# Where the routed experts' weights are split: stored high and low parts, or raw loads split at the place of use

### What does this kernel compute?

```python
x_flat = x.reshape(N, C)                                  # N = 4096, C = 512
shared_out = jnp.einsum('nh,dh->nd', silu(x_flat @ sw1.T) * (x_flat @ sw3.T), sw2)
...
combine = jnp.sum(gates[:, :, None] * one_hot(topk_idx, 8), axis=1)    # top 2 of 8
H = gelu(jnp.einsum('nd,ehd->enh', x_flat, rw1), approximate=False)    # rw1: 8 x 256 x 512
O = jnp.einsum('enh,edh->end', H, rw2)                                 # rw2: 8 x 512 x 256
routed_out = jnp.einsum('end,ne->nd', O, combine)
out = (shared_out + routed_out) / 3
```

### What was edited?

The 16 parts of the routed experts leave the first stage's list of stored parts (80 parts become 64). The raw weights of an expert are loaded straight from the input into the place of its low part. For experts 0 to 4, ScalarE writes the high part within the last `o_out` of the first stage and VectorE then the low part, in place; for experts 5 to 7 both do so in steps 2 to 7 of the second stage, half an expert a step.

```diff
-    d["rw"] = nc.dram_tensor("mid_rw", [ER, P, 2, 2, HS], FP32, kind="Internal").ap()
+    raw_experts = ins["rw"].rearrange("e p (l n) -> p e l n", l=2)
+    keep["w_raw"] = [nc.alloc_sbuf_tensor_at(f"s2_raw{e}", [P, 2, 2, HS], FP32, offset=at + e * 4 * HS * 4) for e in range(ER)]
...
-        PARTS = [("rw", 0), ("rw", 1)] + [(w, k) for w in ("w1", "w2") for k in range(DC)]
+        PARTS = [(w, k) for w in ("w1", "w2") for k in range(DC)]
...
-            last_rw = (ER - 1) * NPART
-            for n in range(2):
-                sp.wait_ge(S[f"part_out{n}"], 16 * (last_rw // 2 + 1))
             sp.wait_ge(S["gu"], G * HC)
             for e in range(EARLY):
-                row = sp.value_load(keep["order"][0:1, 0, e:e + 1], min_val=0, max_val=ER - 1)
-                sp.dma_start(keep["w"][:, bass.ds(row, 1)].bitcast(FP32),
-                             d["rw"][bass.ds(row, 1)].rearrange("o p l s n -> p o l s n")).then_inc(S[f"rw_in{e}"], 16)
+                sp.dma_start(keep["w_raw"][e][:, :, 1], raw_experts[:, e]).then_inc(S[f"rw_in{e}"], 16)
...
+            def routed_hi(e):
+                act.wait_ge(S["gu"], G * HC)
+                act.wait_ge(S[f"rw_in{e}"], 16)
+                act.activation(keep["w"][:, e, :, 0], keep["w_raw"][e][:, :, 1], ACT.Copy).then_inc(S["rw_hi"], 1)
+
             def o_out(g):
                 for m in range(TG):
+                    if g == G - 1:
+                        routed_hi(m)
+                        if m == TG - 1:
+                            routed_hi(EARLY - 1)
                     act.wait_ge(S["mm2"], g * TG + m + 1)
...
             signal(dve.scalar_tensor_tensor(keep["route"][:, 0], token_list[:, 1], float(P), token_list[:, 0],
                                             ALU.mult, ALU.add), "route")
+            for e in range(EARLY):
+                dve.wait_ge(S["rw_hi"], e + 1)
+                dve.tensor_tensor(keep["w"][:, e, :, 1], keep["w_raw"][e][:, :, 1], keep["w"][:, e, :, 0],
+                                  ALU.subtract)
... second stage
+        LATE = [(e, layer) for e in range(EARLY, ER) for layer in range(2)]
+        LATE_AT = 2
...
             for e in range(EARLY, ER):
-                row = sp.value_load(order[0:1, 0, e:e + 1], min_val=0, max_val=ER - 1)
-                sp.dma_start(w[:, bass.ds(row, 1)].bitcast(FP32),
-                             d["rw"][bass.ds(row, 1)].rearrange("o p l s n -> p o l s n")).then_inc(S[f"w_in{e}"], 16)
+                sp.dma_start(w_raw[e][:, :, 1], raw_experts[:, e]).then_inc(S[f"w_in{e}"], 16)
...
+            def late_hi(i):
+                n = i - LATE_AT
+                if 0 <= n < len(LATE):
+                    e, layer = LATE[n]
+                    act.wait_ge(S[f"w_in{e}"], 16)
+                    act.activation(w[:, e, layer, 0], w_raw[e][:, layer, 1], ACT.Copy).then_inc(S["w_hi"], 1)
...
-            straight(RT, [(2, gelu), (1, x_hi_), (3, o_copy), (2, h_hi), (3, wo_hi), (0, choose)])
+            straight(RT, [(2, gelu), (1, x_hi_), (3, o_copy), (2, h_hi), (0, late_hi), (3, wo_hi), (0, choose)])
...
+            def late_lo(i):
+                n = i - LATE_AT
+                if 0 <= n < len(LATE):
+                    e, layer = LATE[n]
+                    dve.wait_ge(S["w_hi"], n + 1)
+                    dve.tensor_tensor(w[:, e, layer, 1], w_raw[e][:, layer, 1], w[:, e, layer, 0],
+                                      ALU.subtract).then_inc(S["w_lo"], 1)
...
-            straight(RT, [(1, x_lo_), (2, h_lo), (3, wo_lo), (0, choose)])
+            straight(RT, [(1, x_lo_), (2, h_lo), (0, late_lo), (3, wo_lo), (0, choose)])
...
-                if i < EARLY:
-                    pe.wait_ge(E[f"rw_in{i}"], 16)
-                elif i < ER:
-                    pe.wait_ge(S[f"w_in{i}"], 16)
+                if EARLY <= i < ER:
+                    pe.wait_ge(S["w_lo"], 2 * (i - EARLY) + 1)
```

More of the change, by code:

```diff
@@ L139, in stage_shared @@
                  "w_hi w_lo ones sig dve pe_rank ~rec_out zeroed ~zero_out ~route ~tile_in0 ~tile_in1 ~tile_in2 ~tile_in3 "
-                 "~rw_in0 ~rw_in1 ~rw_in2 ~rw_in3 ~rw_in4 "
+                 "rw_in0 rw_in1 rw_in2 rw_in3 rw_in4 rw_hi "
                  "xt_in xt_hi xt_lo gu silu hmul h_hi h_lo mm2 o_ready ~o_out0 ~o_out1 one_hot list_ps list_sum hash_members hash_total_read hash_rank_read "
@@ L274, in raw_part @@
                 e, (name, k) = v // NPART, PARTS[v % NPART]
-                src = ins["rw"][e, :, k * HS:(k + 1) * HS] if name == "rw" else ins[name][e, :, k]
-                sp.dma_start(w_raw[:, v % 2], src).then_inc(S[f"part_in{v % 2}"], 16)
+                sp.dma_start(w_raw[:, v % 2], ins[name][e, :, k]).then_inc(S[f"part_in{v % 2}"], 16)
             def store_part(v):
                 e, (name, k) = v // NPART, PARTS[v % NPART]
-                dst = d["rw"][e, :, k] if name == "rw" else d["w"][e * 2 + 2 + (name == "w2"), :, k]
-                sp.dma_start(dst, part[v % 2]).then_inc(S[f"part_out{v % 2}"], 16)
+                sp.dma_start(d["w"][e * 2 + 2 + (name == "w2"), :, k], part[v % 2]).then_inc(S[f"part_out{v % 2}"], 16)
             sp.wait_ge(S["w_lo"], NU)
@@ L486, in hash_slots @@
                 op(dve.tensor_copy(rec[:, :, TOKEN], token_no[:]))
-                op(dve.tensor_copy(keep["order"][0:1, 0, 0:ER], expert_no[0:1, 0:ER, 0]))
             def rank_weights():
@@ L818, in stage_routed @@
         ps = lambda n, s, t=FP32: ctx.enter_context(nc.psum_tensor("s2_" + n, s, t))
-        S = sems(nc, ctx, "s2_", "w_in5 w_in6 w_in7 wo_in0 wo_in1 wo_hi wo_lo tx x_hi x_lo mm1 "
+        S = sems(nc, ctx, "s2_", "w_in5 w_in6 w_in7 w_hi w_lo wo_in0 wo_in1 wo_hi wo_lo tx x_hi x_lo mm1 "
                  "gelu th h_hi h_lo mm2 o_ready o_out0 o_out1 o_out2 o_out3 "
@@ L826, in stage_routed @@
         ident = keep["ident"]
-        w, x = keep["w"], keep["x"]
+        w, w_raw, x = keep["w"], keep["w_raw"], keep["x"]
         ctx.enter_context(nc.sbuf_tensor("s2_loaded_ahead", [P, (ROUTED_BYTES + AHEAD_BYTES) // 4], FP32, side="right"))
@@ L902, in load @@
                     for n in range(2):
-                        sp.wait_ge(E[f"part_out{n}"], 16 * ER * 5)
+                        sp.wait_ge(E[f"part_out{n}"], 16 * ER * 4)
                     sp.wait_ge(E["zero_out"], 16 * (NB + 1))
@@ L1135, in down @@
                 pe.wait_ge(S["h_lo"], i + 1)
+                if EARLY <= i < ER:
+                    pe.wait_ge(S["w_lo"], 2 * (i - EARLY) + 2)
                 wait_for(pe, S["o_ready"], i - 1)
```

### What did one profiled run look like?

How to read it: one execution, slowest core, us unless ns; L and a number is a source line. 1 busy time by engine, 2 the same in 40 slices (tenths; PEclk the granted TensorE clock), 3 DMA queues, 4 the chain that set the end, 5 groups by cost and what they waited for, 6 DMA issues and landing times. The chain is left out here.

```text
span 2595.9 us, 40713 instructions
## 1 busy us (share of the span) xinstructions
PE 2476.0 (95%) x12551; PEld 2058.9 (79%) x12553; DVE 1141.7 (44%) x1746; ACT 900.9 (35%) x1451; POOL 555.3 (21%) x498
## 2 busy tenths in 40 slices
PE   8999999998999599999999969999969999999999
PEld 4788888877888488888888859999958888888876
DVE  4655455432333144343434336666733323332356
ACT  2333333324555222222222236666632222222233
POOL 1100000002222166657656520000001111111000
PEclk9999999998999799999999989999989999999999
DMA  7699898877444643364344246666631111111035
GB/s 289 219 329 324 296 335 306 316 281 277 141 142 145 245 155 114 114 239 128 105 152 148 89 180 245 224 238 223 242 132 33 33 28 28 33 33 29 19 105 170
DMA packets 137648, 446.60 MB, mean 172 GB/s; under 512 B 30578, under 2 KB 33074, under 8 KB 118368
## 3 DMA queue, kind: packets, MB, share of 16 engines
q1 hardware_dynamic: 109904, 342.78, 37.5%
q0 software_dynamic: 18736, 60.80, 7.7%
q10 hardware_dynamic: 8928, 41.98, 4.2%
HBM read 541.93 MB, written 161.58 MB: 271 GB/s over the span
## 5 line engine op out<-in xcount | busy, mean ns | idle before, releaser
L93 PE MATMUL s_g<-wx_hi,s_x_hi 128*128 128x512 f32 x512 | 206.7, 404 | 6.6 <-DVE s_x_lo L1931 4.0
L95 PE MATMUL s_g<-wx_hi,s_x_lo 128*128 128x512 f32 x512 | 201.8, 394 | 0.0
L94 PE MATMUL s_g<-wx_lo,s_x_hi 128*128 128x512 f32 x512 | 201.2, 393 | 0.0
L1665 DVE TENSOR_TENSOR s_w_lo<-s_w_raw,s_w_hi 128x1024 fp32r<-128x1024 f32 x128 | 151.0, 1222 | 68.0 <-ACT s_w_hi L1617 66.4
L93 PE MATMUL s_g<-s_w_hi,s_c_hi 128*128 128x512 f32 x384 | 152.4, 397 | 0.0
L93 PE MATMUL s_h_ps<-s_x_hi,s_w_hi 128*128 128x256 f32 x512 | 145.8, 285 | 6.4 <-DVE s_w_lo L1665 6.4
L95 PE MATMUL s_g<-s_w_hi,s_c_lo 128*128 128x512 f32 x384 | 149.8, 390 | 0.0
L94 PE MATMUL s_g<-s_w_lo,s_c_hi 128*128 128x512 f32 x384 | 149.4, 389 | 0.0
L95 PE MATMUL s_h_ps<-s_x_hi,s_w_lo 128*128 128x256 f32 x512 | 145.6, 284 | 0.0
L94 PE MATMUL s_h_ps<-s_x_lo,s_w_hi 128*128 128x256 f32 x512 | 145.6, 284 | 0.0
L1832 POOL DMA_INDIRECT s_y<-mid_hash_out,s_rec x32 | 31.4, 982 | 484.9 <-DMA s_rec<-mid_rec 480.1
(11 more groups left out here) (355 smaller groups left out, 6850.3 us busy)
## 6 DMA issues: line engine op xcount, KB each, us to landing
s_half<-mid_w ACTq DMA_DIRECT2D x128, 2048.0 KB
s_w_raw<-in_w SPq DMA_DIRECT2D x64, 512.0 KB, 6.1
mid_w<-s_x_grp SPq DMA_DIRECT2D x32, 1024.0 KB, 5.3
mid_w<-s_pool_b SPq DMA_DIRECT2D x32, 1024.0 KB, 4.9
s_w_raw<-in_w1h SPq DMA_DIRECT2D x16, 2048.0 KB, 8.3
s_w_raw<-in_w2h SPq DMA_DIRECT2D x16, 2048.0 KB, 7.5
mid_routed<-s_o_sb SPq DMA_DIRECT2D x72, 256.0 KB, 2.4
s_w<-mid_rw SPq DMA_DIRECT2D x8, 2048.0 KB, 19.8
```

The lines of the kernel that those rows point to most:

```text
L93: pe.matmul(out, a_hi, w_hi, start=first, stop=False, skip_group_check=True)
L94: pe.matmul(out, a_hi, w_lo, start=False, stop=False, skip_group_check=True)
L95: return pe.matmul(out, a_lo, w_hi, start=False, stop=last, skip_group_check=True)
L1665: dve.tensor_tensor(lo[:, c], raw[:, c], hi[:, c], ALU.subtract).then_inc(S[name + "_lo"], 1)
```

### What were the times without the change?

| | before |
|---|---|
| median time | 2596.1 us |
| profiled execution, own time | 2597.59 us |
| profiled execution, span | 2595.9 us |
| PE busy (share of span) | 2476.0 us (95%) |
| PE weight load | 2058.9 us (79%) |
| DVE busy | 1141.7 us (44%) |
| ACT busy | 900.9 us (35%) |
| last matmul of the first stage starts | 580.23 us |
| first matmul of the second stage starts | 584.25 us |
| last `down` matmuls of the second stage start | 870.4 us |

### What was predicted before the run?

TensorE was taken to bound the first stage, and a store wait behind expert loads to cost time at the second's start. Store wait -7.0, clock -2.5, boundary -0.5, late splits +2.0 sum to -8 us: 2588 us, range 2583 to 2595.

### What happened to the run time?

The kernel needs nearly the same time, 0.46% less.

The kernel after takes 2588.03 us (median of 6 runs, 2583.29 to 2591.59) against 2598.2 us before, beside it on the same chip: a ratio of 0.9954, interval 0.9942 to 0.9966. Measured once more, in 8 runs against 14 of before, the same kernel gave 2590.24 us against 2598.78 us, ratio 0.9968, interval 0.9957 to 0.9979. By these ratios the gain is 8 to 12 us.

What follows compares the result with a forecast made beforehand.

Steps and rivals of the forecast that it cites:

- Nothing in the first stage: First stage, bound by TensorE (busy 129.1 of 130 us): the 16 parts leaving it, with their stores, give no time there.
- The store wait goes, 7.0 us, and 2.5 us of slow clock behind it: Start of second stage: halved load bytes end TensorE's 7.0 us idle behind the fifth result's copy, plus 2.5 us lower clock.
- The boundary between the stages gives 0.5 us: Between stages: ScalarE's last copy comes up to 2 us earlier, but VectorE's fifth split ends the stage; gain 0.5 us.
- The late splits cost 2 us, 0.3 us a step: Six second-stage steps: splits fall mostly into idle time, but the weights' low part precedes the next x_lo; 2 us in all.
- The sum: Whole kernel: -7.0 - 2.5 - 0.5 + 2.0 = -8 us, which makes 2588 us.
- The way to the other side: Second stage, step 2: expert 5 lands 6 us late, six splits delay 1.2 us each; 2599 us; slower given 0.06.

### Why was the prediction right, and which terms were mis-sized?

The measured outcome comes from one buffer wait at the start of the second stage. ScalarE's copy of the fifth result needed the buffer of the first, whose store had been issued on SyncE's queue, at 596 us, behind the weight loads: the last three of eight, 2 MB each, landed about 20 us, and 1 MB of Wo 28 us, after their issue at 585 to 588 us. The store landed 21.3 us after its own. TensorE stood idle for 7.0 us and then ran at 1.2 GHz for nearly 6 us more. With that wait alone taken away, by four spare result buffers and with all loads and stores as before, the kernel took 2591.7 us against 2600.2, ratio 0.9971 (0.9962 to 0.9980), or 7.5 us. The whole change measured 0.9954 (0.9942 to 0.9966) and, again, 0.9968 (0.9957 to 0.9979).

Below, the x_hi of a tile, ScalarE's copy of its turned x to the high part, is the tile's time mark.

- **"Nothing in the first stage": right.** TensorE was busy 129.1 of 130 us there before and after. With the 16 stored parts put back into the changed kernel it took 2587.0 us, against 2590.2 us without them, intervals overlapping.
- **"The store wait goes, 7.0 us, and 2.5 us of slow clock behind it": right in mechanism and size.** From the x_hi of tile 6 to that of tile 8 it was 16.92 us before (608.31 to 625.23) and 7.78 us after (608.83 to 616.61): 9.1 us, against the 9.5 forecast. With the spare buffers alone it was 8.23 us.
- **"The boundary between the stages gives 0.5 us": mis-sized.** It gives 1.75 us (from the last matmul of the first stage to tile 0 it was 5.1 us before, 3.4 us in all four profiles in which experts 0 to 4 came raw, 5.1 to 5.7 us in all four in which they did not). The last copy of the shared result no longer waits for a store; VectorE's last split ends at 582.7 us, near the forecast 582.5, but the next stage's first matmul starts at 583.07, 0.4 us behind it, and not 584.25 as before.
- **"The late splits cost 2 us, 0.3 us a step": mis-sized.** From tile 2 to tile 6 the x_hi took 14.20 us before and 14.71 us after (14.58 us in two other profiles with the same splits), so 0.4 to 0.5 us in four of the six steps. ScalarE's 1.06 us fall into the gap in which it waited for the turned h, and only the split of VectorE ahead of x_lo shows. The last two steps lie in the 7.78 us from tile 6 to tile 8, where their cost cannot be told apart.
- **The sum: right, with some luck.** In the profiles the stretch up to tile 12 is 8.2 us shorter (1.75 at the boundary, 6.4 behind it), where 8 was forecast. The boundary gave 1.3 us more than forecast and four late steps cost 0.7 us less than their 1.2, and 2.2 us that no term of the forecast covers took most of that back. TensorE got back its full clock at about 590.5 us before and at about 594 us after, which cost the profiled execution 1.6 us between tiles 0 and 2; 0.6 us more went between tiles 8 and 12, at full clock, and these runs show no cause for it. The first of these looks like scatter and not like a part of the change: in the other two profiles with the same instructions there the clock came back at about 588 and 590 us. They ran at the low clock for some 4 us between tiles 8 and 12 instead (18.0 us from mark to mark, not 16.6), and needed 48.8 and 48.9 us from tile 0 to tile 12, against 49.5, so that they saved 8.9 and 8.8 us in all. In the Trainium skill, "TensorE: Matmul & The Clock Gate", Part 1, has the number of matmuls at the low clock change from run to run of one kernel. These traces agree: in two profiles of the same changed kernel the full clock came about 11 and 5 us after the second stage's first matmul.
- **The way to the other side, ScalarE held up by expert 5 in step 2, did not open, but it is real.** With only the late three experts raw, the load stood behind 10 MB of early ones and ScalarE waited 5.2 us; the kernel gained 0.0008 of its time, which is not clear of nothing. In the whole change the raw early loads had landed before the second stage (VectorE's last split of them ended at 582.7 us), and ScalarE did not wait for expert 5.

In the timed runs the two halves of the change do not add up to it: with only experts 5 to 7 raw the ratio was 0.9992, with only experts 0 to 4 raw 0.9991, each with an interval that reaches gains of 4 to 5 us. Each leaves one wait standing (5.2 us for expert 5, or 3.1 us for the first store and the clock behind it), and in the whole change both are gone. The profiles up to tile 12 do not show this gap: there the halves save 3.9 and 5.2 us, and the whole 8.2 to 8.9. So how much more than its halves the whole is worth stays open.

What else stays open: from tile 12 to the end the profiled executions took 1951.1 to 1957.8 us, though all kernels are alike there, and the two measurements of the changed kernel differ by 0.0014. Whether the part of its gain above 8.2 us is more than that scatter, these runs cannot say.

### What carries over to other kernels?

Look for the result buffer whose store was issued behind a run of large loads: here the price did not show on the DMA row but in one idle gap of TensorE and the slow clock behind it, and four spare buffers bought nearly as much (7.5 us) as halving the bytes of the loads (8 to 12 us). Judge a cut in DMA traffic by the wait it shortens past its slack, not by its bytes: 24 MB less in a stage bound by TensorE gave nothing that shows, and with only the early or only the late experts raw the timed gain was 2 us, about a quarter of the smaller measured gain of both, as either left a wait standing. When work is moved to an engine that takes its instructions in order, check what the load it now waits for stands behind: with only the late experts raw ScalarE stood 5.2 us for a load that TensorE needed only from tile 5 on.

### What did the runs show of the hardware?

- A 256 KB store issued behind loads on the same queue landed after 21.3 us. With the same loads and stores, but the stores issued from ScalarE's queue, the first took at most 13.6 us and the second 14.0; the median of all 72 such stores, most of them issued when the DMA engines were less than half busy, was 2.4 us. "DMA: Bandwidth & Descriptors", Queues, rings and completion order, in the Trainium skill, says that each DMA engine takes packets in turn from the queues that have work. The 7 us between the two queues agree with it; the 14 us that remain were spent beside full engines (share 1.02 from 600 to 620 us).
- The clock's return after the gap between the stages came at about 588, 590, 590.5 and 594 us in four profiles whose second stage began within 2 us of each other, and the stretch from tile 0 to tile 2 took from 8.35 to 10.4 us in them. A difference of that size in one profile is no evidence for a change.
